# Seven tiles normalized between evacuations, gathers begun in the node scores, combine with norm and store in pieces, sorted rows loaded first

**Profiler page.** The page is one execution under the profiler, slowest core; times in us unless marked ns, Lnnn a source line. Parts: engine busy times, 40 slices in busy tenths (PEclk is TensorE's granted clock), DMA queues, the critical chain, the costliest instruction groups (busy, mean ns, idle before and its releaser), DMA issues. The chain is left out here.

```text
span 3840.6 us, 53672 instructions
## 1 busy us (share of the span) xinstructions
PE 3022.3 (79%) x13256; PEld 2245.7 (58%) x13257; DVE 1815.0 (47%) x3478; ACT 861.7 (22%) x1462; POOL 2061.3 (54%) x2020
## 2 busy tenths in 40 slices
PE   5378888888888852899950889999999988649991
PEld 4255555666666642566630777788888864425551
DVE  5466667666666674011137334444445454511114
ACT  5100000000000022322210323233232224612320
POOL 0577777777666237222211777777777730543230
PEclk9678888888888965899975999999999999769996
DMA  4455555454444225222244555555555510332226
GB/s 147 134 150 161 146 147 149 143 145 140 127 124 121 54 98 187 97 80 82 78 139 138 159 154 157 151 151 157 151 150 148 147 51 2 128 131 84 86 82 217
DMA packets 313359, 489.08 MB, mean 127 GB/s; under 512 B 55129, under 2 KB 213146, under 8 KB 312986
## 3 DMA queue, kind: packets, MB, share of 16 engines
q0 software_dynamic: 95232, 263.59, 23.2%
q1 hardware_dynamic: 199592, 194.23, 16.4%
q10 hardware_dynamic: 18388, 29.78, 2.3%
HBM read 404.97 MB, written 82.42 MB: 127 GB/s over the span
## 5 line engine op out<-in xcount | busy, mean ns | idle before, releaser
L808 POOL DMA_INDIRECT room<-h_table,src_idx x784 | 855.0, 1090 | 309.2 <-issue 234.9
L1975 POOL DMA_INDIRECT em_msg<-xn_table,src_idx x784 | 775.2, 989 | 362.3 <-issue 240.4
L1031 PE MATMUL at_ps<-room,at_member 128*128 128x264 f32 x2336 | 670.0, 440 | 34.5 <-DVE at_member L822 17.6
L1031 PEld LDWEIGHTS at_ps<-room,at_member 128*128 128x128 f32 x2336 | 476.7, 213 | 168.7 <-DVE room L915 46.7
L2056 PE MATMUL em_psa<-em_msg,em_member 128*128 128x256 f32 x2336 | 520.3, 379 | 1.9 <-DVE acc L2006 1.9
L2056 PEld LDWEIGHTS em_psa<-em_msg,em_member 128*128 128x128 f32 x2336 | 443.8, 190 | 62.6 <-DVE acc L2006 2.3
L2049 PE MATMUL em_pse<-em_We,em_attr_t 128*128 128x256 f32 x1552 | 375.9, 398 | 56.9 <-DVE em_msg L2000 56.7
L2000 DVE TENSOR_TENSOR em_msg<-em_pse,em_msg 128x1024 f32<-128x1024 f32 x196 | 230.7, 1219 | 328.0 <-DMA em_msg<-xn_table,src_idx 328.0
L2102 ACT ACTIVATE em_msg<-em_msg 128x1024 f32<-128x1024 f32 x196 | 207.3, 1058 | 712.7 <-DVE em_msg L2000 705.5
L2049 PEld LDWEIGHTS em_pse<-em_We,em_attr_t 128*128 128x128 f32 x1552 | 301.1, 199 | 109.2 <-DVE em_msg L2000 67.6
L1749 POOL DMA_INDIRECT y_table<-room,m0e_dest x112 | 107.4, 959 | 326.8 <-DVE room L1770 321.6
(11 more groups left out here) (368 smaller groups left out, 3611.3 us busy)
## 6 DMA issues: line engine op xcount, KB each, us to landing
at_dst_row<-dst_flat SPq DMA_DIRECT2D x98, 512.0 KB, 5.0
em_attr<-in_edge_attr_dram SPq DMA_DIRECT2D x97, 512.0 KB
room<-x_sorted SPq DMA_DIRECT2D x57, 516.0 KB, 3.4
room<-h_table,src_idx POOLq DMA_INDIRECT x784
at_resets<-reset_flat SPq DMA_DIRECT2D x784, 8.0 KB
m0c_rows<-y_table ACTq DMA_DIRECT2D x7, 1792.0 KB, 8.5
em_msg<-xn_table,src_idx POOLq DMA_INDIRECT x784
m1c_rows<-y_table ACTq DMA_DIRECT2D x7, 1792.0 KB, 10.7
```

The source lines that it names most:

```text
L808: pool.indirect_dma_start(msg[:, s, j, :], None, mem.h_table[:, :], bass.IndirectOffsetOnAxis(ap=mem.src_idx[:, c:c + 1].bitcast(u32), axi ...
L1031: ins = nc.tensor.matmul(ps_a[:, which, 0:MSG], member[which][:, j, :], msg[:, s, c, :], start=(j == 0), stop=False)
L1975: pool.indirect_dma_start(msg[:, s, j, :], None, mem.xn_table[:, :], bass.IndirectOffsetOnAxis(ap=mem.src_idx[:, c:c + 1].bitcast(u32), ax ...
```

**Starting point.**

| what | value |
|---|---|
| device time, median of 3 runs | 3838.6 us (3837.73 to 3838.63) |
| the profiled execution | 3842.38 us, its span 3840.6 us |
| mean granted clock of TensorE | 0.873 of full speed |
| TensorE, VectorE, ScalarE, GpSimd busy | 79%, 47%, 22%, 54% of the span |
| end of the front | the last VectorE copy ends at 116.17 us |
| node scores | clear and first fill from 117.41 us, last cast ends at 134.60 us |
| gathers of attention, GpSimd | 784 of mean 1.09 us, in a row at a pitch of about 1.26 us |
| GpSimd in stretches of attention, busy us of 100 | 78.06 at 800 to 900, 73.71 at 900 to 1000, 60.88 at 1000 to 1100 |
| zeroing matmul before the spread of a batch | 0.50 us at 135.85 us |
| first combine, statistics, norm, store | load issued at 1977.75 us, the next block's first gather at 2097.70 us |
| a ScalarE activation of 128x1024 f32 | mean 1.06 us |

**Task.**

```python
edge_index = jnp.stack([src, dst])
x = x + gat(layernorm(x), edge_index, W, att_src, att_dst, bias)
x = x + moe8(layernorm(x)[None], gamma, beta, Wr, br, W1, b1, W2, b2)[0]
x = x + gine(layernorm(x), edge_index, edge_attr, W_edge, b_edge, W1, b1, W2, b2, eps, gamma, beta)
x = x + moe6(layernorm(x)[None], router..., experts...)[0]

def gat(x, edge_index, W, att_src, att_dst, bias):
    h = jnp.einsum('nf,fhd->nhd', x, W)                # 8 heads of 32
    a_src, a_dst = jnp.sum(h * att_src, -1), jnp.sum(h * att_dst, -1)
    e = leaky_relu(a_src[src] + a_dst[dst], 0.2)
    e_exp = jnp.exp(e - segment_max(e, dst)[dst])
    alpha = e_exp / (segment_sum(e_exp, dst)[dst] + 1e-16)
    return relu(segment_sum(h[src] * alpha[:, :, None], dst).reshape(N, -1) + bias)

def moe8(x, ...):
    # the two largest router logits of a node, softmax over these two as weights w
    # y = sum over both experts e of w_e * (gelu(xn @ W1[e] + b1[e]) @ W2[e] + b2[e])

def gine(x, ...):
    msg = relu(x[src] + edge_attr @ W_edge + b_edge)
    h = (1 + eps) * x + segment_sum(msg, dst)
    h = relu(h @ W1 + b1) @ W2 + b2
    # then a normalization of each feature over all nodes, gamma, beta, relu
```

**Modification.** In the front ScalarE normalizes a tile of the next group after each evacuation, where it normalized all seven in a run; three of VectorE's `norms` come ahead of work on the edge lists. In the node scores GpSimd issues the first ten gathers of attention, and ScalarE clears the accumulator in seven parts, by copies of zeros. In attention the 384-column matmul of zeros that began each batch of the spread is gone: the first tile of a batch begins the sums, and the further tiles are in a loop under a branch; a matmul of eight columns is left once in each step. In the experts the last bias is loaded in the routing block, the first sorted rows are loaded ahead of the second-layer weights, and two experts' weights follow once these rows have landed. A new block does combine, statistics, norm, bias and store in seven pieces of seven tiles, in place of three blocks; ScalarE does one of the two products and the normalization there. Cut to its core:

```diff
             rows(3)
+            norms(3)
             dve.wait_ge(tr_falls, 1)
             v.tensor_reduce(unsorted[:, :], ps_m[0:1, 0, :], AX.X, ALU.max).then_inc(next_step, 1)
-            norms(3)
...
-            def normalize(n):
+            def root(n):
                 act.wait_ge(var_ready, n + 1)
                 nc.scalar.activation(std[:, :], var[:, :], ACT.Sqrt).then_inc(rooted, 1)
+
+            def scaled_room(n):
                 act.wait_ge(normed, n + 1)
-                s = n % XB
                 if n >= XB:
                     act.wait_ge(tr_done, 2 * (n - XB) + 2)
-                for j in range(RT):
-                    t = n * RT + j
-                    nc.scalar.activation(xs[:, s, j, :], mem.X[:, t, :], ACT.Identity,
-                                         bias=minus[:, t:t + 1], scale=mem.rstd[:, t:t + 1]).then_inc(xs_ready, 1)
+
+            def scaled(n, j):
+                t = n * RT + j
+                nc.scalar.activation(xs[:, n % XB, j, :], mem.X[:, t, :], ACT.Identity,
+                                     bias=minus[:, t:t + 1], scale=mem.rstd[:, t:t + 1]).then_inc(xs_ready, 1)
 
             def turned(n, h, u, t0, nt):
                 act.wait_ge(tr_done, u + 1)
@@ -484,63 +487,29 @@
                 if h == 0 and n >= HB_:
                     act.wait_ge(h_stored[s], 16 * (n // HB_))
                     act.wait_ge(a_taken, n - HB_ + 1)
+                if h == 0 and n + 1 < NR:
+                    scaled_room(n + 1)
                 for j in range(nt):
                     t = n * RT + t0 + j
                     act.wait_ge(h_done, t + 1)
                     nc.scalar.activation(hs[:, s, t0 + j, :], ps_h[:, t % 2, 0:WN], ACT.Copy).then_inc(h_taken, 1)
-
-            normalize(0)
-            normalize(1)
+                    if n + 1 < NR:
+                        scaled(n + 1, t0 + j)
+                    if h == 1 and j == 0 and n + 1 < NR:
+                        turned(*halves[u + 1])
+
+            root(0)
+            scaled_room(0)
+            for j in range(RT):
+                scaled(0, j)
+            root(1)
             turned(*halves[0])
             for n, h, u, t0, nt in halves:
-                if u + 1 < len(halves):
+                if h == 0 and u + 1 < len(halves):
                     turned(*halves[u + 1])
+                if h == 1 and n + 2 < NR:
+                    root(n + 2)
                 take(n, h, u, t0, nt)
-                if h == 0 and 1 <= n and n + 1 < NR:
-                    normalize(n + 1)
...
+def gather_rows(pool, mem, msg, landed, k, j):
+
+    c, s = k * SC + j, k % SLOTS
+    pool.indirect_dma_start(msg[:, s, j, :], None, mem.h_table[:, :],
+                            bass.IndirectOffsetOnAxis(ap=mem.src_idx[:, c:c + 1].bitcast(u32), axis=0)).then_inc(landed[s], 16)
...
-            pool.memset(mem.acc[:, :, :], 0.0).then_inc(cleared, 1)
-            pool.wait_ge(cleared, 1)
+            for j in range(AHEAD):
+                gather_rows(pool, mem, msg, landed, 0, j)
+
+        @block.scalar
+        def _(act):
+            for t in range(0, NT, RT):
+                nc.scalar.activation(mem.acc[:, t:t + RT, :].rearrange("p t f -> p (t f)"),
+                                     mem.zeros[:, 0:1].to_broadcast([P, RT * MSG]), ACT.Copy).then_inc(cleared, 1)
+            act.wait_ge(cleared, NR)
...
             for k in range(NS):
-                s = k % SLOTS
                 if k >= SLOTS:
                     pool.wait_ge(slot_read, k - SLOTS + 1)
-                for j in range(SC):
-                    c = k * SC + j
-                    pool.indirect_dma_start(msg[:, s, j, :], None, mem.h_table[:, :],
-                                            bass.IndirectOffsetOnAxis(ap=mem.src_idx[:, c:c + 1].bitcast(u32), axis=0))\
-                        .then_inc(landed[s], 16)
+                for j in range(AHEAD if k == 0 else 0, SC):
+                    gather_rows(pool, mem, msg, landed, k, j)
...
-                    ins = nc.tensor.matmul(ps_s[:, p, 0:CB * PT], zeros[:, 0:P], zeros[:, :],
-                                           start=True, stop=False, skip_group_check=True)
-                    if p == 0 and free is not None:
-                        ins.then_inc(free, 1)
+                        if free is not None:
+                            nc.tensor.matmul(ps_s[:, 0, 0:HEADS], zeros[:, :], zeros[:, 0:HEADS],
+                                             start=True, stop=True, skip_group_check=True).then_inc(free, 1)
                     first, count, before = pairs_loop(pe, mem, b)
-                    with pe.Fori(0, count) as r:
-                        q, t = before + r, tile_of(first, r)
+
+                    def tile(q, t, begins):
                         pe.wait_ge(marked, q + 1)
                         for j in range(CB):
                             ins = nc.tensor.matmul(ps_s[:, p, j * PT:(j + 1) * PT], member_t[:, bass.ds(pair_slot(q) + j * P, P)],
-                                                   tile_at(mem.parts, t), start=False, stop=True, skip_group_check=True)
+                                                   tile_at(mem.parts, t), start=(begins and j == 0), stop=True, skip_group_check=True)
                         ins.then_inc(spread, 1)
+                    tile(before, first, True)
+                    with pe.If(count > 1):
+                        with pe.Fori(1, count) as r:
+                            tile(before + r, tile_of(first, r), False)
...
+            sp.dma_start(m.b_last[:, :, :].rearrange("p e f -> p (e f)"),
+                         a[m.biases[m.hiddens]].rearrange("e f -> (e f)").partition_broadcast(P)).then_inc(early_in, 16)
...
-                    if e + 1 < NE:
+                    if 0 < e and e + 1 < NE:
...
-            dve.wait_ge(w_in[0], 16 * (late + 1))
...
-            for l in range(m.early, LAYERS):
-                act.dma_start(W[l][:, 0, :, :], a[m.weights[l]][0, :, :].rearrange("(k p) n -> p k n", p=P)).then_inc(w_in[0], 16)
-            act.dma_start(b_last[:, :, :].rearrange("p e f -> p (e f)"),
-                          a[m.biases[hiddens]].rearrange("e f -> (e f)").partition_broadcast(P)).then_inc(w_in[0], 16)
+            if late:
+                act.wait_ge(xs_in, 16)
+                for e in range(2):
+                    for l in range(m.early, LAYERS):
+                        act.dma_start(W[l][:, e, :, :], a[m.weights[l]][e, :, :].rearrange("(k p) n -> p k n", p=P)).then_inc(w_in[e], 16)
...
+def phase_combine_norm(nc, mem, m, xn, bias_ap, table):
...
+            def load(n):
+                if n >= BUFS:
+                    sp.wait_ge(taken, n - BUFS + 1)
+                at = n * RT * P * 2
+                sp.dma_start(rows[:, n % BUFS, :, :, :].rearrange("p t w f -> p t (w f)"),
+                             mem.y_table[at:at + RT * P * 2, :].rearrange("(t p w) f -> p t (w f)", p=P, w=2)).then_inc(rows_in[n % BUFS], 16)
+            def store(n):
+                sp.wait_ge(biased, n + 1)
+                sp.dma_start(table[n * RT * P:(n + 1) * RT * P, :].rearrange("(t p) f -> p t f", p=P),
+                             xn[:, tiles_of(n), 0:D]).then_inc(stored, 16)
+            load(0)
+            sp.dma_start(bias[:, :], bias_ap.partition_broadcast(P)).then_inc(bias_in, 16)
+            for n in range(1, BUFS):
+                load(n)
+            for n in range(NR):
+                if n + BUFS < NR:
+                    load(n + BUFS)
+                store(n)
+            sp.wait_ge(stored, 16 * NR)
+        @block.vector
+        def _(dve):
+            v = nc.vector
+            n_line = [0]
+            def then(ins):
+                ins.then_inc(line, 1)
+                n_line[0] += 1
+                dve.wait_ge(line, n_line[0])
+            def combine(n):
+                s = n % BUFS
+                dve.wait_ge(rows_in[s], 16 * (n // BUFS + 1))
+                for j in range(RT):
+                    t = n * RT + j
+                    ins = v.scalar_tensor_tensor(mem.X[:, t, :], rows[:, s, j, 0, :], m.w12[:, t, 0:1], mem.X[:, t, :],
+                                                 op0=ALU.mult, op1=ALU.add)
+                then(ins)
+                dve.wait_ge(weighed, n + 1)
+                v.tensor_tensor(mem.X[:, tiles_of(n), :], mem.X[:, tiles_of(n), :], rows[:, s, :, 1, :], ALU.add).then_inc(taken, 1)
+                dve.wait_ge(taken, n + 1)
+            def row_stats(n):
+                for j in range(RT):
+                    ins = v.bn_stats(stats[:, j, :], mem.X[:, n * RT + j, :])
+                then(ins)
+                v.tensor_tensor(row_sum[:, :], stats[:, :, 1], stats[:, :, 4], ALU.add)
+                v.tensor_tensor(row_diff[:, :], stats[:, :, 1], stats[:, :, 4], ALU.subtract)
+                then(v.tensor_tensor(row_m2[:, :], stats[:, :, 2], stats[:, :, 5], ALU.add))
+                v.tensor_scalar(mem.mean[:, tiles_of(n)], row_sum[:, :], 0.5, None, ALU.mult)
```

(120 more changed lines are left out.)

**Outcome.** Change in run time: -1.7%.

The changed kernel takes 3770.6 us (median of 8 runs, 3767.09 to 3778.38). The kernel before took 3838.2 us beside it. The ratio is 0.9826, with a 95% interval from 0.9815 to 0.9837. That is 67.6 us less; 3785 us were predicted, from 3767 to 3807.

What follows compares the result with a forecast made beforehand. The prediction took five stretches between barriers, each moving all behind it, with GpSimd's gathers almost unbroken in attention until about 950 us. Its terms, 15 + 15 + 6 + 17 = 53 us off, gave 3785 us, from 3767 to 3807.

Steps and rivals of the forecast that it cites:

- The spread: Attention's spread: dropping 98 zeroing matmuls of 0.5 us each, with a branch added, was forecast to change nothing (nil).
- a branch and second loop that cost over 1.1 us a batch: Slower case, attention's 98 batches: TensorE loses over 1.1 us each, about 108 us come back, 3893 us; chance of slower 0.03.
- The front: Front: ScalarE's 3.55 us normalizing run hides under matmuls; five later groups fall from 14.01 to about 11 us; 15 us off.
- The node scores: Node scores: without GpSimd's clear the VectorE chain ends some 4 us earlier; 15 us together with the gathers' lead in attention.
- 12 us for ten gathers ahead: Node scores into attention: ten gathers about 1.26 us apart move ahead of the barrier; their 12 us lead should reach attention's end.
- as had been feared: Node scores: the caveat that seven ScalarE clears, about 13 us, might last as long and cancel the 4 us.
- The experts: Expert layers: first sorted rows loaded first save about 5 us there and 1 in the second expert layer, 6 us.
- Combine and norm: Combine, statistics, norm, bias and stores: seven pieces of 12 us, 8 ahead and 10 behind, 102 us against 119; 17 saved.

**Why the prediction was right in its time and wrong in a step.**

**The main cause.** The kernel became 67.6 us faster (3838.2 to 3770.6 us, ratio 0.9826). Two parts made more than half of it. The first is that the first tile of each batch of attention's spread no longer goes through TensorE's run-time loop (the spread brings the destination scores to the edges, in two batches a step): with the old spread put back alone the kernel took 3796.3 us, 25.7 us more (23.8 us by the two ratios to before, 0.9888 and 0.9826), and the new spread alone in the kernel before took off 23.2 us (3842.0 to 3818.8 us). The second is that combine, statistics, norm, bias and stores run in pieces in one block: 21.7 us by the ends of this stretch in the two traces, 20.7 us within the run that put the three blocks back. That run's whole time rose by less, 14.9 us, or 11.9 us by the ratios; why is open. The rest are the gathers issued ahead, the front, the node scores and the experts' first load, about 3 to 11 us each. The node scores and the experts' load were read from the traces alone; no run put them back.

**The spread: "nil" for leaving out 98 matmuls of zeros and adding a branch.** This step was wrong, and so was the reason why the time might have ended on the other side, a branch and second loop that cost over 1.1 us a batch: the new form is the shorter one. The prediction weighed the 0.5 us matmul (its median is 0.33 us) against a branch, and did not see that the first tile leaves the loop. With the matmul of zeros put back and the first tile still outside, the kernel took 3768.3 us, no more than the changed kernel's 3770.6 us. So the matmul was free as far as the runs resolve; TensorE stood idle behind it anyway. What cost was the loop. The spreads of attention's last 22 steps, each from its first matmul to its last, add up to 112.5 us in the kernel before and to 91.3 us in the changed one, and to 91.6 us with the matmul of zeros put back. No batch has more than two tiles, so a loop that turned twice now turns once. In one step the gap ahead of the second tile of the second batch fell from 1.09 to 0.69 us and the one ahead of its first tile only from 1.01 to 0.87 us, and the first batch took 0.61 us, where it had taken 1.21 us. VectorE waits for the end of this path: its wait before its scans, from step 24 of 49 on, fell from 42.3 us to 22.3 us, and in those 25 steps the distance by which the changed kernel is ahead grew by about 20 us. In the first 24 steps it did not grow. There GpSimd's gathers set the pace: in the kernel before VectorE's scores waited 19 times for gathered rows, 39.6 us together, and never from step 24 on. Those steps also have only 11 of the 48 batches with two tiles. The Trainium skill, in "Advanced Engine Details and Errata", Control Flow Timing, gives about 108 ns for a compare-and-branch. The gaps measured here, 0.69 to 1.09 us, are six to ten times that, and one of 0.87 us stands ahead of a tile outside the loop, so a gap is more than one branch; what else is in it no run here shows.

**The front: 15 us, from 14.01 us to about 11 us for each of five groups.** ScalarE's run of 3.55 us was to hide under TensorE's matmuls. The mechanism was right and the size was off. The front ended 7.5 us earlier in the trace, and with the old order put back the kernel took 3779.2 us, 8.6 us more (6.9 us by the ratios). One undisturbed group does take 11.35 us (transposes at 80.25 and 91.60 us). Near 75 us the trace shows other waits that remain once that run is gone: VectorE's 4.36 us for edge data on their way through DRAM, and ScalarE's 1.94 us for a store. How the shortfall divides among them no run shows. The five groups had been counted as if each had only ScalarE's run to lose.

**The node scores: some 4 us, and 12 us for ten gathers ahead, 15 us together.** The stage between the front and attention became 5.7 us shorter; the copy beside GpSimd's clear fell from 6.97 to 0.37 us, and ScalarE's clear, 11.53 us, set the new end, as had been feared. Without the gathers ahead the kernel took 3782.0 us, 11.3 us more (7.7 us by the ratios, 7.5 us within attention by the traces). The step was right, a little high at most.

**The experts: 6 us.** It was too high for the first layer. The rows landed 4.94 us sooner, as forecast, but TensorE then waited 3.3 us for the weights moved behind them, where it had waited 1.63 us, and 2.4 us went back; that wait the prediction left out. In the trace the way into the first experts gained 2.7 us (41.7 to 44.4 us ahead), and all behind the first gather of the edge messages 2.3 us.

**Combine and norm: 17 us.** The mechanism was right and the size low: from the first load's issue to the next block's first gather 102 us were forecast, and 98.3 us were measured, where the kernel before took 120.0 us. A piece takes 10.53 us, not 12: its bias takes 2.0 us, not 2.4, and its small steps 1.3 us, not 2.3. After the first piece VectorE never waits for a load.

**The sum.** The forecast 53 us were 15 + 15 + 6 + 17. The traces have 7.5 + 5.7 + about 7 for the gathers + about 21 for the spread + 2.7 + 21.7 + 2.3. The spread, counted as nothing, outweighed a front counted double, and the time came out 14.4 us below the forecast. That it lay in the range says little for the spread: with the old spread put back it was 3796.3 us, also inside 3767 to 3807. That the total came so near without one of its two largest terms is luck.

**What to carry to other kernels.**

Where a run-time loop with few turns stands on a path that another engine waits for, put its first turn ahead of it and branch around the rest: the gaps around a loop's turns can cost as much as the matmuls in them. Here the loops had one or two turns; longer ones were not tried. Judge an instruction that is left out by whether it stood in such a gap, and not by its length. A lead given to a producer counts for as long as the producer sets the pace; a shorter consumer chain counts only where that chain does, so ask which stretch each part of a change can reach.

**What the runs showed of the hardware.**

- In this kernel 98 bf16 matmuls of 384 columns, 0.32 to 0.53 us each, cost nothing that shows: with them 3768.3 us, without them 3770.6 us. They lay ahead of tiles that TensorE reached only after a gap.
- In the spreads of the last 22 steps TensorE idled 0.98 us (median) ahead of the first tile of a second batch with two tiles, and 1.09 us ahead of the second, with both in the loop; with the first tile ahead of the loop it idled 0.84 and 0.69 us. In the step shown with the old spread VectorE had marked the last tile at 1080.52 us, and its matmuls began at 1084.73 us.
- A VectorE copy of 128x392 f32 took 6.97 us beside a GpSimd clear and ended 0.21 us after it; in the kernel before with the new spread alone it took 6.83 us and ended 0.22 us after the clear. Without that clear it took 0.37 to 0.45 us beside ScalarE's clear, with GpSimd's gathers beside it or without them.
- In three profiles with the same code in attention but for the free matmul of zeros attention's last step began 41.7, 47.5 and 46.9 us earlier than in the kernel before, with a granted clock of 0.89, 0.91 and 0.90 from 925 to 1285 us. Differences of 5 us in this kernel are therefore not read from one profile alone.
